# Constant matmuls ahead of the cosine groups, earlier rank moves and spread weight fetches in a two-layer transformer kernel

**Profile.** How to read it: one execution, slowest core, us unless ns; L and a number is a source line. 1 busy time by engine, 2 the same in 40 slices (tenths; PEclk the granted TensorE clock), 3 DMA queues, 4 the chain that set the end, 5 groups by cost and what they waited for, 6 DMA issues and landing times.

```text
span 1409.2 us, 28004 instructions
## 1 busy us (share of the span) xinstructions
PE 1247.9 (89%) x9288; PEld 777.7 (55%) x9288; DVE 856.9 (61%) x3070; ACT 840.6 (60%) x1585; POOL 597.9 (42%) x774
## 2 busy tenths in 40 slices
PE   4878799999999999999999999999988887897991
PEld 1223355555555555555555555555555555897981
DVE  4264656666676667576667756665665563362474
ACT  3666577676667766676667666765443442564662
POOL 1000043333344334543444353435344454677795
PEclk9879899999999999999999999999999998999996
DMA  9033095000000000000000000000002011485762
GB/s 347 18 124 150 1 19 2 2 16 1 9 9 24 1 9 9 24 3 7 11 22 9 1 17 2 9 1 17 1 8 83 9 27 57 125 245 161 233 224 98
DMA packets 77740, 75.10 MB, mean 53 GB/s; under 512 B 42424, under 2 KB 53056, under 8 KB 77472
## 3 DMA queue, kind: packets, MB, share of 16 engines
q1 hardware_dynamic: 61824, 43.48, 14.3%
q10 hardware_dynamic: 11232, 20.45, 4.7%
q0 software_dynamic: 4544, 9.38, 1.9%
HBM read 41.48 MB, written 31.81 MB: 52 GB/s over the span
## 4 chain that ended last, share of the span: by engine, by line
PE 57%; DVE 15%; ACT 10%; issue 8%; POOL 7%; POOLq 2%; ACTq 0%; DMA 0%; DVEq 0%; SPq 0%
PE scores L1768 12%; PE outs L1786 9%; PE outs L1916 7%; PE work L1708 7%; PE work L1815 4%; DVE scores L1268 4%; PE scores L1903 3%; DVE ra L1261 3%; ACT a_buf L967 3%; POOL choice_rows L914 2%; ACT ra L973 2%; PE scores L1737 2%; POOL big L892 2%; PE work L1889 2%; PE work L1877 1%
## 5 line engine op out<-in xcount | busy, mean ns | idle before, releaser
L1268 DVE CUSTOM_DVE_ANT_0 scores<-scores,mask_qk 128x512 f32<-128x512 f32 (+3 forms) x512 | 238.8, 519 | 160.2 <-PE scores L1737 159.5
L811 POOL TENSOR_SCALAR_AFFINE_SELECT big<-big 128x256 f32<-128x256 f32 x256 | 101.5, 409 | 475.7 <-ACT big L961 445.1
L961 ACT ACTIVATE big<-scores 128x1024 f32<-128x1024 f32 (+1 forms) x192 | 169.9, 885 | 221.0 <-PE scores L1768 212.6
L967 ACT ACTIVATE a_buf<-scores 128x1024 f32<-128x1024 f32 x256 | 247.9, 1027 | 49.4 <-PE scores L1903 49.2
L1768 PE MATMUL scores<-ra 64*128 64x512 f32 (+3 forms) x1536 | 182.1, 342 | 13.3 <-ACT a_buf L967 4.6
L829 POOL TENSOR_TENSOR big<-big 128x768 f32<-128x768 f32 x64 | 116.8, 1824 | 113.9 <-DVE neg_max_hl L1285 44.4
L1768 PEld LDWEIGHTS scores<-ra 64*128 64x128 f32 x1536 | 120.0, 186 | 63.6 <-issue 38.1
L1786 PE MATMUL outs<-big 128*64 128x512 f32 (+3 forms) x1024 | 153.1, 441 | 0.2 <-DVE yT L1292 0.2
L1916 PE MATMUL outs<-a_buf 128*16 128x512 f32 x1024 | 147.8, 654 | 1.3 <-ACT a_buf L967 1.3
L1261 DVE TENSOR_TENSOR ra<-work,ra 128x512 fp32r<-128x512 f32 x128 | 88.3, 690 | 93.8 <-ACT ra L973 93.8
L1047 ACT ACTIVATE big<-scores,b_sb 128x128 f32<-128x128 f32 x312 | 88.5, 368 | 64.0 <-PE scores L1970 45.8
(11 more groups left out here) (225 smaller groups left out, 2332.5 us busy)
## 6 DMA issues: line engine op xcount, KB each, us to landing
a_buf<-in_w ACTq DMA_DIRECT2D x78, 256.0 KB
sorted_rows<-xrows SPq DMA_DIRECT2D x34, 520.0 KB, 6.7
qkT<-sorted_rows SPq DMA_DIRECT2D x78, 65.0 KB
a_buf<-in_x SPq DMA_DIRECT2D x8, 256.0 KB, 2.6
a_buf<-in_x_T SPq DMA_DIRECT2D x8, 256.0 KB, 3.0
x_rows<-x SPq DMA_DIRECT2D x8, 256.0 KB
a_buf<-in_w SPq DMA_DIRECT2D x1, 2048.0 KB, 8.1
ra<-x_rows SPq DMA_DIRECT2D x8, 256.0 KB
```

Source lines behind the costliest of these rows:

```text
L961: activation(prob1(g, i), d[:, :, 0:256] if i == 2 else d, ACT.Exp, scale=SCALE1).then_inc(unit_free("pair", g, i), 1)
L967: activation(prob0(c)[:, i * 1024:(i + 1) * 1024], unit_wait(act, "cosine", c, i), ACT.Exp).then_inc(unit_free("cosine", c, i), 1)
L1268: return v.tensor_tensor_reduce(scores_, scores_, mask_qk[:, SEQ - width:SEQ], -1.0, 3e38, ALU.add, ALU.min, neg_max[:, qt, j:j + 1])
```

**Timings so far.**

| | us |
|---|---|
| median of 3 runs | 1395.15 (1394.64 to 1400.2) |
| profiled execution | 1410.89 |
| its span | 1409.2 |
| TensorE matmul busy | 1247.9 (89%) |
| VectorE busy | 856.9 (61%) |
| ScalarE busy | 840.6 (60%) |
| GpSimd busy | 597.9 (42%) |

**Reference program.**

```python
x = x + _L0_attn_ref(_layernorm(x), ...)   # 16 heads of 8: softmax(g * cosine(q, k)) v, the "memory stage"
x = x + _L0_ffn_ref(_layernorm(x), ...)    # 8 experts of 32, top 1, gelu
x = x + _L1_attn_ref(_layernorm(x), ...)   # 16 heads of 64, causal softmax, projection
x = x + _L1_ffn_ref(_layernorm(x), ...)    # 8 experts of 512, top 2, gelu, layer norm
```

**Change tried.**

- `keep_clock` issues eight matmuls of constant bf16 tiles, without a wait, ahead of the place of each cosine group in steps 0 to 5 of pass -2 and in all of pass -1 (28 groups, 224 matmuls). Their result in `outs[:, 0]` is not used. The wait for the folded weights moves from step 5 to step 0 of pass -1.
- VectorE empties the rank bank (`ranks_moved`) right after the maxima of step 6.
- The value rows `("v", f, 2, 0)` of step 7 move between the transposes of queries and keys.
- ScalarE issues two weight fetches in each of steps 1 to 5 of the last full pass, ten ahead, where it issued six in a row in step 6.
- `pick` and `neg_max_T` become bf16.

```diff
-W1_RING, W1_AHEAD = RING, 6
+W1_RING, W1_AHEAD = RING, 10
...
-        pick = sb("pick", [P, P], F32R)
+        pick = sb("pick", [P, P], BF16)
...
-        neg_max_T = sb("neg_max_T", [P, 2, SEQ], F32R)
+        neg_max_T = sb("neg_max_T", [P, 2, SEQ], BF16)
...
-                if p == 7 and f is not None:
-                    values_moved(f, 2, 0)
...
-                if (o.i, p) == (LAST_PASS - 1, 6):
-                    act.wait_ge(tables_ready, 1)
-                    for n in range(W1_AHEAD):
-                        weights_wanted(n)
...
+                if p == 7 and f is not None:
+                    values_moved(f, 2, 0)
...
+                if o.i == LAST_PASS - 1 and 1 <= p <= W1_AHEAD // 2:
+                    act.wait_ge(tables_ready, 1)
+                    weights_wanted(2 * p - 2)
+                    weights_wanted(2 * p - 1)
...
+                if p == 6 and t is not None:
+                    ranks_moved(t)
...
                 if p == 6 and t is not None:
-                    ranks_moved(t)
                     slots1(t)
...
+            def keep_clock(o):
+
+                if (o.i == -2 and o.p < 6) or o.i == -1:
+                    for n in range(8):
+                        mm(outs[:, 0, 0:P], ident_b[:], ones_b[:], start=True, stop=True)
...
+                if (o.i, p) == (-1, 0):
+                    pe.wait_ge(weights_ready, 1)
+                keep_clock(o)
                 if o.cosine(0) is not None and p != GELU_STEP:
                     cosines(o.cosine(0))
...
-                if p == 7 and f is not None:
-                    values1_rows(f, 2, 0)
-
...
+                keep_clock(o)
                 if o.cosine(1) is not None:
                     cosines(o.cosine(1))
...
                     operand_transposed(0, h, 0)
+                if p == 7 and f is not None:
+                    values1_rows(f, 2, 0)
+                if p == 7 and h is not None:
                     operand_transposed(1, h, 0)
```

More of the change, by code:

```diff
@@ L187, in work_order @@
         add(h, ("qkv0", h, 2))
-    if p == 7:
-        add(f, ("v", f, 2, 0))
     add(o.pair(2), ("q", o.pair(2)))
@@ L210, in work_order @@
     if p == 7:
-        add(h, ("qT", h, 0), ("kT", h, 0))
+        add(h, ("qT", h, 0))
+        add(f, ("v", f, 2, 0))
+        add(h, ("kT", h, 0))
     if p == 1:
```

**Outcome.** The edit saved 1.5% of the run time.

The changed kernel takes 1376.87 us (median of 4 runs, 1374.7 to 1377.43) against 1397.68 us before (median of 4, 1394.64 to 1401.63): a ratio of 0.9848 with the 95% interval 0.982 to 0.9876, 20.8 us less. The profiled execution after took 1376.79 us, 0.1 us from its median, so being profiled did not make that run longer. That of before took 1410.89 us, 13 us over its median: its last stretches ran at a lower clock than those of the changed kernel (0.94 against 0.98 in the last two causal passes, 0.90 against 0.93 behind them), so not all of the 34 us between the two spans belongs to the change.

The account below looks back on a forecast made before the run. TensorE was taken to bound the stages where the change acts, at full clock later but with holes and a lower clock early. Terms 4 + 5 + 5 + 3 = 17 us off 1395 us gave 1378 us, range 1362 to 1391.

Parts of the forecast that it names:

- Four terms: Gains claimed for added clock matmuls 4 us, early rank-bank emptying 5, spread weight fetches 5, bf16 `pick` 3; sum 17 us.
- The constant matmuls: Early stage, 35 to 175 us: full clock returns up to 19 us, the added groups cost about 13; net gain 4 us.
- The failed step: Early stage: clock return up to 19 us against about 13 us of added matmuls, partly falling into waits, nets 4 us.
- The longest hole: Early stage: the longest TensorE holes, where VectorE and ScalarE prepare the operands, were said to stay; no size given.
- The ranks: Step 6: emptying the rank bank ahead of the split and low parts returns about 5 of 8.3 us waited.
- The discount: Step 6: of the 8.3 us rank-bank wait, what exceeds the 5 us returned becomes a wait for the maxima.
- The fetches: Six issues in a row make TensorE wait 5.7 us for ScalarE; two per step in idle time return about 5.
- Bf16 pick: Narrow `pick` matmuls: 272 ns in f32 against 226 in bf16; weight loads overlap, so 3 us taken.
- The bound of 12 us: Narrow `pick` matmuls: at 256 places, 272 against 226 ns would save 12 us at most.
- The value row: Moved value row of step 7: said to change nothing that could be priced.

**Why the prediction came close, with its terms off.**

1376.87 us was measured where 1378 us was predicted, inside the range. The main cause of the gain is the order of work around two short waits: VectorE empties the rank bank ahead of other work (8.6 us of the timeline lost when that alone is undone), and ScalarE no longer issues six weight fetches in a row (5.5 us when that alone is undone). With the constant matmuls and bf16 left out, so that only the moves remained, the kernel took 1377.92 us. Four terms made the sum, and two of them were off by about 4 us in opposite directions. That the sum came so close is in part luck.

**The constant matmuls: 4 us predicted, nothing measured.** The prediction expected a full clock to give back up to 19 us in the first 175 us, less part of the 13 us that the matmuls cost. Without them the kernel took 1376.8 us, the same. They did raise the clock, which in these traces is either 1.00 or 0.50, half clock: from 35 to 175 us the granted clock was 0.91 on average with them and 0.84 without. But a group of eight took 0.62 us and not 0.5, and all of them kept TensorE busy for 18.8 us; its total in that stretch rose from 109.3 to 113.0 us, and the first normalized causal product came at 188.7 us with them and at 188.9 us without. On the chain of work that ended last they have some 7 us ahead of that product, about what the cosine value products lose. The failed step is the net gain: a clock that rises because work was added returns only what exceeds that work. The longest hole, where TensorE waits for VectorE to prepare operands, stayed, as the prediction had said: TensorE is idle for 4.6 us from 78.3 us on with the matmuls, and for 5.3 us at the same place without.

The early stretch also has a scatter of its own. Executions with the same early instructions reached that product at 188.7 and 192.4 us; from 34 to 42 us the granted clock was 1.00 in the first and 0.79 in the second. The Trainium skill, "TensorE: Matmul & The Clock Gate", section "What's actually happening", says that the observation behind the gate runs free and does not restart with a kernel, so that the point of a transition varies from run to run. By that, the same program may fall into half clock at different places, which the two figures bear out. So the 3.6 us by which the changed profile led here, close to the 4 us that were predicted, are no evidence for the term. That the clock alone makes this lag is not shown: a kernel without the constant matmuls had 0.79 in the same 8 us and came at 188.9 us.

**The ranks: 5 us predicted, 8.6 us measured.** The mechanism was right: the transposed maxima found their bank full for 8.3 us in all. With only the emptying put back, that wait returned to 8.3 us and the timeline grew by 8.6 us behind the first causal product. The discount was the error: the prediction let 3 us become a wait for the maxima themselves, and none of it did. From 190 to 957 us TensorE never waits for them, before or after. Their wait grew from 3.3 to 5.4 us in all, but in the first 190 us, where there are no ranks yet.

**The fetches: 5 us predicted, 5.5 us measured.** With six in a row put back, ScalarE spends 5.66 us in issuing, TensorE waits 5.7 us for it, and the last two causal passes take 5.5 us longer. Ten fetches in pairs of 1.4 to 1.7 us cost nothing visible.

**Bf16 pick: 3 us predicted, about 2 us measured,** by 1.6 us over the six passes with cosine groups and 0.4 in the last two. The bound of 12 us beside this term was misread: it counts 256 narrow matmuls, but the row of before lists 128 of them, so 272 against 227 ns make 5.8 us at most. The wider matmuls with pick hardly changed (399 against 391 ns at 512 columns). The weight loads of pick, in the changed kernel and in the one with f32 pick:

```profile
L1769 PEld LDWEIGHTS scores<-neg_max_T,pick x512: 92/93/143, 161.2 to 1171.5; 64*128 64x128 bf16 x171
```

```profile
L1769 PEld LDWEIGHTS scores<-neg_max_T,pick x512: 183/185/326, 164.7 to 1177.2; 64*128 64x128 f32 x171
```

The load halves, 185 to 93 ns, and 512 of them would be 47 us if they were on the path; as only about 2 us came back, nearly all of it lies beneath running matmuls. The Trainium skill, "TensorE: Matmul & The Clock Gate", section "Weight-path perf modes — Fast Weight Load (FWL) and DoubleRow", says that a faster load is used for weights of 128 columns that are not fp32, and puts it at about twice the speed. The trace agrees with 1.99 times.

**The value row: no price predicted, a small loss measured.** The row moved between the transposes of queries and keys. With it put back, the six passes took 767.1 us instead of 768.3, so the move costs 1.2 us there, and it also lowers what the ranks bring.

**What stays open.** The parts do not add to 20.8 us: by the timelines they are 8.6 + 5.5 + 2.0 - 1.2 = 14.9 us, and some 2 us more come from the ranks and the value row acting on each other. Part of the rest is scatter, as by the medians the ranks alone cost 12.8 us and the fetches 6.7. The 14 runs of the kernel before lie 11 us apart (1391.08 to 1402.09), the four of the changed one 3 us (1374.7 to 1377.43); between the fastest of them the change is worth 16.4 us. What sets the scatter is open: with the ranks put back ten runs lay 9.2 us apart, and with f32 pick four lay 9.7 us apart, but with f32 pick and no constant matmuls six lay 2.9 us apart.

**What to carry to other kernels.**

When two results share buffers that are filled in turn, look for the reader that empties one late: a 0.18 us instruction at the wrong place of VectorE's order made TensorE wait more than 1 us in each of six passes, and the wait was listed in the profile under its line. Spread DMA issues of a compute engine over its idle steps rather than in a row, since each of the six held ScalarE for almost 1 us. Judge matmuls that are added for the clock by when the next real result arrives, not by the clock, and repeat the profile before a few microseconds of an early stage are credited to anything.

**What the runs showed that was not expected.**

The same instructions reached the first normalized causal product at 188.7 us in one execution and at 192.4 us in others, with the granted clock falling at other places: a difference of 3.7 us at the start of this kernel needs no change of the program.

Adding 224 matmuls raised the mean granted clock from 0.84 to 0.91 over 140 us, and yet the first normalized causal product moved by 0.2 us and the time by 0.1 us.

Moving one row of values between two transposes, which was given no price, cost 1.2 us over the six passes with cosine groups.
